# Layer 0 of a twelve-layer decoder: attention in blocks of 32 tokens instead of 128

**Trace summary.** The page is one execution under the profiler, slowest core; times in us unless marked ns, Lnnn a source line. Parts: engine busy times, 40 slices in busy tenths (PEclk is TensorE's granted clock), DMA queues, the critical chain, the costliest instruction groups (busy, mean ns, idle before and its releaser), DMA issues.

```text
span 2195.0 us, 30457 instructions
## 1 busy us (share of the span) xinstructions
PE 1927.2 (88%) x11159; PEld 1499.4 (68%) x11184; DVE 1293.8 (59%) x2814; ACT 1060.2 (48%) x2432; POOL 642.5 (29%) x682
## 2 busy tenths in 40 slices
PE   7999799878998877978999998985999978999796
PEld 5888467667777764457888885664888844555576
DVE  3555468645666674654444444477444467888756
ACT  3333377614455444753333331464433349888342
POOL 1222210012322322111222222453222134888412
PEclk9999888969999997989999998995999998999889
DMA  4000350120011010002332321001132200000011
GB/s 203 25 25 1 78 105 1 52 77 1 1 39 37 1 37 37 1 1 85 126 103 97 130 94 36 1 1 36 47 133 93 82 1 36 1 1 1 0 59 39
DMA packets 25624, 105.59 MB, mean 48 GB/s; under 512 B 3642, under 2 KB 9530, under 8 KB 21508
## 3 DMA queue, kind: packets, MB, share of 16 engines
q1 hardware_dynamic: 23316, 101.87, 13.6%
q0 software_dynamic: 1728, 1.58, 0.7%
q10 hardware_dynamic: 432, 0.20, 0.0%
HBM read 97.56 MB, written 6.07 MB: 47 GB/s over the span
## 4 chain that ended last, share of the span: by engine, by line
PE 66%; DVE 15%; ACT 9%; issue 4%; POOL 3%; DMA 2%; SPq 0%; DVEq 0%; POOLq 0%; ACTq 0%
PE ps L145 59%; PE ps L262 7%; ACT AR L148 5%; DVE AR L162 4%; DVE AR L151 2%; DVE Y L151 2%; DVE AR L159 1%; DVE stt L325 1%; POOL R L151 1%; POOL AR L151 1%; DMA AR<-sq 1%; DVE X L156 1%; DVE W L159 1%; POOL rs L151 1%; ACT AR L1661 1%
## 5 line engine op out<-in xcount | busy, mean ns | idle before, releaser
L145 PE MATMUL ps<-R 128*128 128x512 f32 (+3 forms) x4944 | 880.3, 343 | 69.5 <-POOL R L151 47.9
L145 PEld LDWEIGHTS ps<-R 128*128 128x128 f32 (+1 forms) x4944 | 751.2, 194 | 185.3 <-issue 33.7
L148 ACT ACTIVATE AR<-AR 128x128 f32<-128x128 f32 (+3 forms) x617 | 297.2, 551 | 209.8 <-DVE AR L162 106.8
L151 POOL TENSOR_TENSOR R<-W,R 128x768 fp32r<-128x768 f32 (+2 forms) x110 | 180.9, 1656 | 577.4 <-ACT R L1915 496.6
L151 DVE TENSOR_TENSOR AR<-ps,AR 128x512 f32<-128x512 f32 (+4 forms) x298 | 159.6, 553 | 243.7 <-PE ps L145 217.8
L262 PEld LDWEIGHTS ps<-cf,AR 128*128 128x128 f32 (+2 forms) x1296 | 163.4, 149 | 171.2 <-issue 59.8
L145 PE MATMUL ps<-AR 128*128 128x128 f32 (+5 forms) x1984 | 257.5, 334 | 14.7 <-DVE AR L151 7.7
L262 PE MATMUL ps<-cf,AR 128*128 128x128 f32 (+2 forms) x1296 | 215.0, 290 | 52.2 <-ACT AR L148 13.9
L145 PE MATMUL ps<-W,AR 128*128 128x256 f32 (+3 forms) x1200 | 217.0, 354 | 25.5 <-ACT AR L1351 12.6
L1941 ACT CAST R<-AR 128x512 fp32r<-128x512 f32 x148 | 92.0, 621 | 301.8 <-DVE AR L151 292.1
L151 POOL TENSOR_TENSOR AR<-AR 128x512 f32<-128x512 f32 (+2 forms) x124 | 127.0, 1024 | 373.5 <-DVE AR L151 209.1
(11 more groups left out here) (181 smaller groups left out, 1949.5 us busy)
## 6 DMA issues: line engine op xcount, KB each, us to landing
W<-in_wts SPq DMA_DIRECT2D x14, 1920.0 KB, 8.2
AR<-shd SPq DMA_DIRECT2D x32, 512.0 KB, 3.6
W<-in_wts SPq DMA_DIRECT2D x4, 2048.0 KB, 8.2
AR<-shd SPq DMA_DIRECT2D x20, 384.0 KB, 3.4
W<-in_wts SPq DMA_DIRECT2D x5, 1280.0 KB, 7.5
AR<-shd SPq DMA_DIRECT2D x20, 256.0 KB, 3.9
W<-in_wts SPq DMA_DIRECT2D x2, 1536.0 KB, 7.1
AR<-shd SPq DMA_DIRECT2D x20, 128.0 KB, 3.6
```

The source lines that it names most:

```text
L145: return self.e.matmul(o, l, r, start=start, stop=stop, skip_group_check=True)
L148: return self.e.activation(o, i, f, bias=bias, scale=scale)
L151: return self.e.tensor_tensor(o, a, b, op)
```

**Old kernel.**

| | us |
|---|---|
| three runs | 2200.98, 2223.9, 2219.81 (median 2219.81) |
| the profiled execution: its own time | 2197.09 |
| its span in the trace | 2195.0 |
| PE busy in the span | 1927.2 (88%) |
| DVE / ACT / POOL busy | 1293.8 / 1060.2 / 642.5 |

**Computes.**

```python
qkv = jnp.einsum('sbh,ph->sbp', x, w_qkv)            # s = 8 steps, b = 128 sequences
qkv = qkv.reshape(s, b, NUM_KV_HEADS, GROUP_SIZE)    # 4 groups: 4 query heads, one k, one v, of 128
...
scores = jnp.einsum('bhsd,bhtd->bhst', q, k) * scale
attn = jax.nn.softmax(scores, axis=-1)
out = jnp.einsum('bhst,bhtd->bhsd', attn, v)
out = out.transpose(2, 0, 1, 3).reshape(s, b, NUM_HEADS * HEAD_DIM)
return jnp.einsum('sbe,he->sbh', out, w_proj)
```

**Modification.** Tokens come in an order in which a block of 32 holds all 8 steps of four sequences. A *unit* u is now 512 tokens (n of two halves) and all four heads of a group: 8 units instead of 32 iterations, for the same scores.

- Scores: one mask product, then 16 fp32 products with 32 columns of k as weights and 128 moving columns (32 queries of four heads). The four of one i write to the four different quarters of the bank's partitions.
- The bank now holds scores with keys on partitions. VectorE turns it 32 by 32 (`e.e.transpose`) on reading, does the maximum and the subtraction in SBUF, later the sum and the reciprocal, and after POOL's multiplication turns it back. PE and ScalarE have no part in turning any more.
- Values: 16 fp32 products with 32 rows (the keys of one block) and 128 columns of weights. The four of one i read four different row quarters and write four different banks. VectorE and ScalarE copy two of these banks each.
- o: the four heads of a group are summed in the bank, so there are 32 o jobs of four products where there were 64 of two, and half as many additions into `Y`.
- Order: the values of a unit stand among the products of the next group (`value_places`); the v products of group 0 come first of all. Weights of a group are rounded in one piece of 1024 columns and one of 256, into two sets of tiles. k, v, S and P lie in unused columns of the weight slots.

```diff
-    m0 = np.where(p[:, None] % 16 == p[None, :] % 16, 0.0, NEG)
+    m0 = np.where(p[:, None] % 4 == p[None, :] % 4, 0.0, NEG)
...
+            def products(g):
+                some = [(x, g, h, n) for n in range(2) for x, h in (("q", 0), ("q", 1), ("q", 2), ("q", 3), ("k", 0))]
+                vs = [("v", g, 0, n) for n in range(2)]
+                return vs + some if g == 0 else some + vs
+
+            def work(self, g):
+
+                return ([("o", g - 1, b) for b in range(8)] if g else []) + (self.products(g + 1) if g < 3 else [])
+
+            @staticmethod
+            def value_places(g):
+
+                return ((5, 8), (10, 14), (10, 14), (4, 6))[g]
...
+                    for h in range(4):
+                        t = e.mm(k[:, 0:256], self.o[g % 2][:, 1024 * h + 128 * b:1024 * h + 128 * (b + 1)], wo[:, h, :],
+                                 h == 0, h == 3)
...
                 e.mm(k, identb, cbc("m0"), True, False)
-                for x in range(2):
-                    c0 = 128 * (2 * b + x)
-                    for h in range(2):
-                        t = e.mm(k[:, 256 * x + 128 * h:256 * x + 128 * (h + 1)], q[:, 1024 * h + c0:1024 * h + c0 + 128],
-                                 k_[:, c0:c0 + 128], False, x == h == 1)
+                for i in range(4):
+                    for j in range(4):
+                        c = 128 * i + 32 * j
+                        t = e.mm(k[32 * j:32 * (j + 1), tok(i)], self.k[:, 512 * n + c:512 * n + c + 32], q4[:, :, c:c + 32],
+                                 False, i == 3)
                 t.then_inc(T.scored.sem, 1)
+            def pe_values(self, e, u):
...
+                for i in range(4):
+                    for j in range(4):
+                        r = slice(32 * j, 32 * (j + 1))
+                        t = e.mm(banks[4 + j][:, tok(i)], self.v[r, tok(4 * n + i)], self.P[n][r, tok(i)], True, True)
+                t.then_inc(T.valued.sem, 1)
...
-                        pe_turn(e, self.E[j % 4], banks[4 + 2 * j % 3]).then_inc(T.turned.sem, 1)
...
+                for g in range(4):
+                    self.pe_scores(e, 2 * g)
+                    self.pe_scores(e, 2 * g + 1)
+                    for n, job in enumerate(self.work(g)):
                         self.pe_job(e, job)
+                        if n in self.value_places(g):
+                            self.pe_values(e, 2 * g + self.value_places(g).index(n))
...
+            def gathering(self, u, j):
+
+                g, n = divmod(u, 2)
+                to = self.o[g % 2].rearrange("p (m t j c) -> p j t m c", m=32, t=8, j=4)[:, j, 4 * n:4 * n + 4]
+                return to, banks[4 + j].rearrange("p (t m c) -> p t m c", t=4, m=32)
...
+                def soft(u):
+                    S, m = self.S[u % 2], self.m[u % 2]
...
+                    e.e.transpose(S, banks[2 + u % 2]).then_inc(e.sem, e.up())
+                    e.settle()
+                    e.red(m, s3, ALU.max).then_inc(e.sem, e.up())
+                    e.settle()
+                    e.tt(s3, s3, m.unsqueeze(2).broadcast_to([128, 16, 32]), ALU.subtract).then_inc(T.softed.sem, 1)
...
+                def turn(u):
+                    e.wait_ge(*T.scaled.at(u + 1))
+                    e.wait_ge(*T.valued.at(u - 1))
+                    e.e.transpose(self.P[u % 2], self.S[u % 2]).then_inc(T.turned.sem, 1)
...
+                for g in range(4):
+                    soft(2 * g)
+                    for n, job in enumerate(self.work(g)):
                         self.dve_job(e, job)
+                        if n == 0:
+                            soft(2 * g + 1)
+                        elif n in (1, 2):
+                            rows(2 * g + n - 1)
+                        elif n in (3, 5):
+                            turn(2 * g + (n - 3) // 2)
+                        if n in self.value_places(g):
+                            gather(2 * g + self.value_places(g).index(n))
...
-        xT = np.ascontiguousarray(xT.reshape(128, 2, 8, 8, 16).transpose(0, 1, 3, 2, 4)).reshape(128, 2, 1024)
+        xT = np.ascontiguousarray(xT.reshape(128, 2, 8, 8, 4, 4).transpose(0, 1, 3, 4, 2, 5)).reshape(128, 2, 1024)
```

More of the change, by code:

```diff
@@ L419, in __init__ @@
                 for job in order:
-                    if job[0] == "o" and job[1] == 7:
+                    if job[0] == "o" and job[1] == 3:
                         self.emptied[job] = N[l].added.at(job[2] + 1)
@@ L439, in products @@
[L439 to L451, removed]
@@ L487, in pe_job @@
+                    e.wait_ge(*T.gath_d.at(2 * g + 2))
+                    wo = chunk(first_chunk[self.l] + g)[:, 1536:2560].rearrange("p (h n) -> p h n", h=4)
+                    for h in range(4):
+                        t = e.mm(k[:, 0:256], self.o[g % 2][:, 1024 * h + 128 * b:1024 * h + 128 * (b + 1)], wo[:, h, :],
+                                 h == 0, h == 3)
                 elif job[0] == "v":
-                    _, g, t0 = job
-                    e.wait_ge(*loaded(first_chunk[self.l] + g // 2))
@@ L509, in pe_scores @@
                 T = self.T
[L510 to L517, removed]
+                g, n = divmod(u, 2)
+                for job in self.products(g):
+                    if job[0] != "v" and job[3] == n:
+                        e.wait_ge(*self.emptied[job])
@@ L557, in pe @@
+                for b in range(8):
+                    self.pe_job(e, ("o", 3, b))
+                    if b >= 3:
+                        pe_turn_state(e, self.l, b - 3)
+                for b in range(5, 8):
                     pe_turn_state(e, self.l, b)
@@ L581, in dve, with gather @@
+                def gather(u):
+                    self.need_gather(e, u)
+                    for j in (2, 3):
+                        t = e.e.tensor_copy(*self.gathering(u, j))
+                    t.then_inc(T.gath_d.sem, 1)
                 for job in self.products(0):
                     self.dve_job(e, job)
[L583 to L597 removed]
@@ L602, in dve @@
+                for b in range(8):
+                    self.dve_job(e, ("o", 3, b))
+                    if b >= 2:
+                        dve_norm(e, self.l, b - 2)
+                for b in range(6, 8):
                     dve_norm(e, self.l, b)
@@ L606, in act_split @@
                 for src, o, part in self.parts(g):
-                    e.wait_ge(*loaded(first_chunk[self.l] + g // 2))
-                    if g:
-                        e.wait_ge(*T.worked.at(self.place[self.products(g - 1)[-1]] + 1))
-                    e.e.copy(self.half(self.WH, o, 2 * src.shape[2]), src).then_inc(T.wh.sem, 1)
+                    e.wait_ge(*loaded(first_chunk[self.l] + g))
+                    if g >= 2:
+                        e.wait_ge(*T.worked.at(self.place["k", g - 2, 0, 1] + 1))
+                    e.e.copy(self.half(self.WH[g % 2], o, 2 * src.shape[2]), src).then_inc(T.wh.sem, 1)
             def act_job(self, e, job):
```

233 lines of the change are left out of this document (96 added, 137 removed).

**Predicted.** PE's instruction list was taken to bound layer 0: 8.7 + 2.8 + 142.9 + 2.0 + 1.2 + 3.5 = 161.1 against 246.3 us, 85 less. From about 2210 that gave 2125 us; range 75 to 100 us less, chance 0.70.

**After the run.** Change in run time: -4.4%.

| | before | after |
|---|---|---|
| median beside each other, four runs each | 2218.84 us | 2115.57 us |
| lowest to highest | 2200.98 to 2223.90 | 2109.85 to 2128.74 |
| profiled execution | 2197.09 | 2109.85 |
| last state copy of layer 0 ends | 246.3 | 162.55 |

The ratio is 0.956, 95% interval 0.949 to 0.963; measured again later with six runs, 0.960 (0.955 to 0.966). Of the 87.2 us between the two profiled executions, 83.8 lie in layer 0.

What follows compares the result with a forecast made beforehand.

Steps and rivals of the forecast that it cites:

- PE is the bound, and stays it: Layer 0: PE's list sets the time, falling by 57.6 to 142.9 us; work off DVE, ACT or POOL gains nothing itself.
- Four quarters abreast at 0.125 per four: Layer 0 scores and values: four small MATMULs overlap in 0.125 us; units take 1.3 for scores, 1.1 for values.
- The dear turning: Rival, chance 0.07: each DVE turning takes 3.4 us, not 0.69; PE waits 27 us in all, kernel at 2152.
- Less overlap: Rival, chance 0.15: score and value tiles overlap less; 2141 us if instruction pace limits, 2165 with no overlap.
- Half pace: Rival, chance 0.03: PE's clock stays at its lower level in layer 0, doubling its 142.9 us; kernel at 2268.
- No effect: Rival, chance 0.02: layer 1 would wait for something layer 0 hides now, leaving the kernel at 2210 us.
- Emptying PSUM doesn't become the bound: Layer 0, against a skill rule: DVE's row sums give 17.7 us of a 35 us group on PE.
- Waits in all, 2.0: Layer 0: 2.0 us put for all waits of PE, given thin covers.
- Group 3's covers: Layer 0's last group, o jobs only: slack of 0.4, 0.65 and 0.35 us before PE would wait, called thin.
- Start: Layer 0's beginning: v products need no rounded halves, so PE begins at 8.7 us, not 10.8; slow 2.8 stays.
- Groups of about 35: Layer 0's groups 1 and 2 were to take about 35 us each.
- Tail 3.5: Layer 0 after the last o job: 3.5 us where 8.2 were, including 1.2 for norm, turning and copy.

Runs made afterwards that it cites:

- the worst order tried: Changed kernel with score products issued one column quarter after another and value products one row quarter after another: layer 0 ends at 187.32 us; median 2152.18 us, ratio 0.9745 to before.
- with two terms: Changed kernel with layer 0's q and k jobs leaving out weights' high half times inputs' low half, four MATMULs instead of six: layer 0 ends 12.1 us earlier.

**Why the prediction was right.**

- *PE is the bound, and stays it:* right. PE is busy 99% of 30 to 150 us; work added to PE came out at the end nearly one to one (by the second count 14.1 of 14.6, 10.8 of 11.0, 13.2 of 13.1), work added to DVE by 3.0 of 11.
- *Four quarters abreast at 0.125 per four:* right. 1.02 for 32 is 0.127 per four, 1.11 for the values 0.139; units of 1.34 and 1.11 against 1.3 and 1.1. The fours themselves start 0.109 apart, as single MATMULs do; the rest lies at the ends of the block. What no row showed, four row quarters abreast, is shown now. The bound from above was too high for a reason the prediction didn't see: neighbouring quarters overlap even in the worst order tried, which costs 24 us, not 40.
- *The dear turning:* out, at 0.70 to 0.71 against 0.69 taken (by the reciprocal's row the upper bound is 3.5, not 3.4). *Less overlap* by the pace of instructions: out, 32 MATMULs start in 1.02 us, 0.032 each. *Half pace:* out for the new blocks, the granted clock is 1.00 from 30 to 150 us. The rival is real for a kernel in which PE does stop: with two terms the clock fell behind a wait of 2.46 us. *No effect:* out, what layer 0 gains stays.
- *Emptying PSUM doesn't become the bound:* right; PE waits 0.2 us for it in the whole layer, and even with PE's q and k jobs a third shorter what stops PE is the weights.
- *Waits in all, 2.0:* too many; 0.4 measured. Group 3's covers of 0.4 and 0.65 held, and doubling the turnings showed how thin they are. The sum also left out, without a reason, 13.9 of the 35.0 us of slow pace and waits before that it could not place (35.0 less 2.8, 5.9, 4.2 and 8.2). They are gone after the change, so this came right, but no run shows why; 5.6 of them are waits of PE for ScalarE's copies of turned squares and values (L649 3.3, L643 2.3), which the prediction passed over.
- *Start:* first matmul 8.72 against 8.7. The first 32 take 5.6 us and not 3.6, so 2.0 of the slow 2.8 are in them; the 60 behind them keep 0.229. The slow pace is TensorE's clock: PE did nothing before 8.72, the first 20 or so MATMULs start 0.213 apart, and at 12.93 us, where the profile's first record of the granted clock (1.00) lies, the pace changes to 0.112. In the kernel before, the first MATMULs start 0.427 apart and the record lies at 16.49. This moment moves from run to run, and the end of the layer with it.
- *Groups of about 35:* 36.4. By the single prices one is 35.7 (8 x 1.72 + 10 x 1.36 + 2 x 1.79 + 2 x 2.4); the other 0.7 is mostly in the q and k products. In the single records these MATMULs start 0.227 apart, but the second behind the o jobs starts 0.42 after the first, the second behind a block of scores or values 0.34 after the first, and such a block 0.32 after the last MATMUL ahead of it: about 0.1 on either side of such a block, on top of the 0.1 that the prediction had in each.
- *Tail 3.5:* 4.4 (162.55 less 158.1, the last o job's end). One turning was counted behind the last norm, but three queue there, 0.97 apart.

So the mechanism is right, and that the sum comes within 1.5 us (162.55 against 161.1, 83.8 us less against 85) is partly luck: PE's list came out about 3 us longer and the tail 0.9, the waits 1.6 and the slow start 0.8 shorter. The time of 2125 rested on a middle of 2210 for before, between its profile and its median; the two lengths of layer 1 probably stand behind that 1%, and 2125 lies between the two medians after.

**What to carry to other kernels.**

When an engine is busy 95% of a stretch, price the change by its list, start to start, and check the order of the rest only for covers; here that gave the layer to within 1.5 us, with errors of up to 3 us that partly cancelled. Small products in quarters of the array gain by going round the quarters, not by finishing one first: the same 32 MATMULs take 1.0 or 2.4 us by the nesting of two loops. Measure an edit where it is, at the end of its own stage, when a later stage comes in two lengths that differ by more than the edit. And where a few MATMULs are slow without a wait in the rows, look at the granted clock before blaming another engine.

**What the runs showed of the hardware.**

A VectorE subtraction with both operands in SBUF waited while GpSimd's rounding ran: in the single records it started at 54.33, GpSimd's first rounding ran from 53.21 for 2.40 us, and the subtraction ended at 56.16, as if it had run its 0.69 only from 55.47 on, 0.14 ahead of the rounding's recorded end. The same 0.14 stands at 92.56 (rounding until 92.01) and in the run with two terms, where the subtraction began at 27.60, just behind the rounding at 27.45, and took 2.74. GpSimd's second rounding, of 256 columns, took 1.19 behind the one at 53.21 and 0.73 in group 0. The subtraction before the change read PSUM and took 0.692. The Trainium skill, SBUF — State Buffer, section SBUF: two separate sides, has a rule for this: an operation of VectorE with two SBUF inputs and one of GpSimd that reads SBUF take a shared pair of ports in turn, and the one that comes second is held back for the whole instruction. The trace agrees, and with GpSimd moved away the time fell to 0.69.

TensorE's clock was at its lower level where PE had stood still. In the run with two terms it was 0.51 from 31.00 to 34.40 after a stop of 2.46 us, and MATMULs of 512 columns started 0.427 apart there and 0.227 elsewhere. In the changed kernel, with waits of 0.2 at most between the start and the tail, it was 1.00 from 30 to 150 us. At the start, after 8.72 us without a MATMUL, products of 128 columns started 0.213 apart at first and 0.112 from 12.93 on.
